# The experts' first unit of products, made inside the conditioned attention's last steps

### What is the reference?

```python
def _L0_cond2_ref(x, emb, ...):
    ...
    o = jnp.einsum('bhqk,bhkd->bhqd', attn, v)
    o = jnp.swapaxes(o, 1, 2).reshape(b, n, dim)
    return o + o @ W_out

def _L0_ffn_ref(hidden_states, gate_w, expert_gate_up, expert_down, shared_gate_up, shared_down, shared_gate_vec):
    def _silu_mul(gu, inter):
        return jax.nn.silu(gu[:, :inter]) * gu[:, inter:]
    x = hidden_states.reshape(-1, H)
    router_logits = x @ gate_w.T
    routing_probs = jax.nn.softmax(router_logits.astype(jnp.float32), axis=-1)
    topk_w, topk_idx = jax.lax.top_k(routing_probs, K)
    topk_w = topk_w / topk_w.sum(axis=-1, keepdims=True)
    combine = (jax.nn.one_hot(topk_idx, E, dtype=x.dtype) * topk_w[..., None]).sum(1)
    shared = _silu_mul(x @ shared_gate_up.T, SI) @ shared_down.T
    shared = shared * jax.nn.sigmoid(x @ shared_gate_vec.T)
    def step(acc, ew):
        w_gu, w_d, cw = ew
        h = _silu_mul(x @ w_gu.T, I)
        return (acc + h @ w_d.T * cw[:, None], None)
    sparse, _ = jax.lax.scan(step, acc0, (expert_gate_up, expert_down, combine.T))
    return (shared + sparse).reshape(orig_shape)

x = x + _L0_ffn_ref(_L0_cond2_ref(x, cond_2048[:, None, :], ...), ...)
```

### Which lines change?

Two PSUM banks, a silu buffer and some semaphores now belong to both blocks. In the attention's step 25 and behind it, TensorE issues unit 0's twelve products in pieces of 2, 3, 4 and 3, the last ones behind the last output product; ScalarE ends the attention with unit 0's silu. In the experts' block unit 0 has neither products nor silu. The softmax and routing pieces on VectorE, the exponential on ScalarE and the transposes of the routing weights stand later in the units.

```diff
@@ adaln_block: TensorE
+            def ffn_products(m, n):
+                for k in range(m, n):
+                    first_unit(pe, ffn, k, slice(0, HALF))
...
                         if 1 <= g <= QUADS:
                             values(g - 1)
+                        if g == QUADS:
+                            for kind, m in last[0:2]:
+                                pe.wait_ge(mx_done if kind == "score" else exp_done, m + 1)
+                            pe.wait_ge(ffn["gu_ready"], 1)
+                            pe.wait_ge(ffn["y_ready"], 4)
+                            ffn_products(0, 2)
...
                 if 1 <= g <= QUADS:
                     out_turned(g - 1)
+                if g == QUADS:
+                    ffn_products(2, 5)
...
+            ffn_products(5, 9)
             batch_product(B - 1)
+            ffn_products(9, 12)
@@ adaln_block: ScalarE, at its end
+            act.wait_ge(ffn["g_psum"], 1)
+            nc.scalar.activation(ffn["act_g0"], ffn["gu_bank"][0][:], ACT.Silu,
+                                 scale=1.0 / (WFS * YS)).then_inc(ffn["g_act"], 1)
@@ new helper
+def first_unit(pe, a, m, rows):
+    u, j, k = m // (3 * J), m // 3 % J, m % 3
+    w, y = ((a["w_hi"], a["y_hi"]), (a["w_hi"], a["y_lo"]), (a["w_lo"], a["y_hi"]))[k]
+    mm = pe.matmul(a["gu_bank"][u][:], w[:, 0, (u * J + j) * P:(u * J + j + 1) * P], y[:, j, rows],
+                   start=(m % (3 * J) == 0), stop=(m % (3 * J) == 3 * J - 1))
+    if m % (3 * J) == 3 * J - 1:
+        mm.then_inc(a[("g_psum", "u_psum")[u]], 1)
@@ ffn_block
-    CW_AT = 4
+    CW_AT = 6
...
-        act_g = sb("act_g", [P, 2, HALF])
+        act_g = (held["act_g0"], sb("act_g", [P, HALF])[:])
...
-        GB, UB, LB, MB = [ctx.enter_context(nc.psum_tensor(f"fb{i}", [P, HALF], F32))
-                          for i in range(4)]
+        GB, UB = held["gu_bank"]
+        LB, MB = [ctx.enter_context(nc.psum_tensor(f"fb{i}", [P, HALF], F32)) for i in range(2)]
@@ ffn_block: TensorE
                 if u:
                     pe.wait_ge(g_act, u)
-                product(GB, c, 0, hf, g_psum)
-                if u:
+                    product(GB, c, 0, hf, g_psum)
                     pe.wait_ge(prod_ready, u)
-                product(UB, c, J, hf, u_psum)
+                    product(UB, c, J, hf, u_psum)
@@ ffn_block: ScalarE
-            act.wait_ge(chain, 3)
-            nc.scalar.activation(ex[:].rearrange("p i e -> p (i e)"),
-                                 ex[:].rearrange("p i e -> p (i e)"), ACT.Exp).then_inc(exps, 1)
             for u in range(units):
-                act.wait_ge(g_psum, u + 1)
-                if u >= 2:
-                    act.wait_ge(prod_ready, u - 1)
-                nc.scalar.activation(act_g[:, u % 2, :], GB[:], ACT.Silu,
-                                     scale=1.0 / GS).then_inc(g_act, 1)
+                if u:
+                    act.wait_ge(g_psum, u + 1)
+                    if u >= 2:
+                        act.wait_ge(prod_ready, u - 1)
+                    nc.scalar.activation(act_g[u % 2], GB[:], ACT.Silu,
+                                         scale=1.0 / GS).then_inc(g_act, 1)
+                if u == 1:
+                    act.wait_ge(chain, 3)
+                    nc.scalar.activation(ex[:].rearrange("p i e -> p (i e)"),
+                                         ex[:].rearrange("p i e -> p (i e)"), ACT.Exp).then_inc(exps, 1)
@@ ffn_block: VectorE, in the loop over the units (what stood ahead of it is now in functions)
-                nc.vector.tensor_tensor(prod[:, u % 2, :], UB[:], act_g[:, u % 2, :],
+                nc.vector.tensor_tensor(prod[:, u % 2, :], UB[:], act_g[u % 2],
                                         ALU.mult).then_inc(prod_ready, 1)
+                if u == 0:
+                    last_rows()
...
                                         ALU.mult).then_inc(h_made, 1)
+                if u == 0:
+                    logits_in()
...
                                                op1=ALU.subtract).then_inc(lo_ready, 1)
-                if u < 3:
-                    routed(u + 1)
+                if u == 0:
+                    last_gate()
+                if u == 1:
+                    dve.wait_ge(exps, 1)
+                if 1 <= u < 5:
+                    routed(u - 1)
```

More of the change, by code:

```diff
@@ L1287, in adaln_block @@
         oT = sb("oT2", [P, J, NT])
-        free_bank = [ctx.enter_context(nc.psum_tensor(f"cb{i}", [P, HALF], F32))[:] for i in range(3)]
+        free_bank = [b[:] for b in ffn["gu_bank"]] + [ctx.enter_context(nc.psum_tensor("cb2", [P, HALF], F32))[:]]
         v_bank, x_bank, qk_bank = [ctx.enter_context(nc.psum_tensor(f"cb{i}", [P, HALF], F32))[:]
@@ L1842, in ffn_buffers @@
                                     "wf": [P, 2, 6 * P]},
-                 ("w_in", "wf_in0", "wf_in1", "gu_ready", "d_ready", "y_ready", "lg_read"))
+                 ("w_in", "wf_in0", "wf_in1", "gu_ready", "d_ready", "y_ready", "lg_read", "g_psum", "u_psum",
+                  "g_act"))
 def ffn_loads(sp, dram, a):
@@ L1901, in ffn_block @@
         y_ready, lg_read = held["y_ready"], held["lg_read"]
-        g_psum, g_act, u_psum, prod_ready = (sem(n) for n in ("g_psum", "g_act", "u_psum", "prod_ready"))
+        g_psum, g_act, u_psum, prod_ready = held["g_psum"], held["g_act"], held["u_psum"], sem("prod_ready")
         h_made, hi_ready, lo_ready, d_done = (sem(n) for n in ("h_made", "hi_ready", "lo_ready", "d_done"))
@@ L1989, in _ @@
                     pe.wait_ge(gu_ready, c + 1)
-                if u == 0:
-                    pe.wait_ge(y_ready, 4)
                 if u == 1:
@@ L2070, in routed, with logits_in, last_rows, last_gate @@
                                             ALU.mult).then_inc(cw_ready, 1)
[L2072 to L2087, removed]
+            def logits_in():
+                dve.wait_ge(lg_read, B - 1)
+                dve.wait_ge(lg_psum, 1)
+                link(nc.vector.tensor_copy(lg[:, TILES - TC:].rearrange("p i e -> p (i e)"),
+                                           LB[:, (TILES - TC) * E:TILES * E]), 1)
+                link(nc.vector.tensor_reduce(mx[:], lg[:], AX.X, ALU.max), 2)
+                link(nc.vector.tensor_tensor(ex[:], lg[:], over_experts(mx[:]), ALU.subtract), 3)
+            def last_rows():
+                dve.wait_ge(y_hi_ready, 1)
+                nc.vector.scalar_tensor_tensor(out=y_lo[:, :, last], in0=yT[:, :, last], scalar=YS,
+                                               in1=y_hi[:, :, last], op0=ALU.mult,
+                                               op1=ALU.subtract).then_inc(y_lo_ready, 1)
+            def last_gate():
+                dve.wait_ge(gate_ready, 1)
+                nc.vector.tensor_scalar(gate[:, last], gate[:, last], 0.5, 0.5, ALU.mult,
+                                        ALU.add).then_inc(gate_ready, 1)
+                link(nc.vector.memset(pr[:], -1.0), 4)
             for u in range(units):
@@ L2163, in program @@
         ffn["stored"] = stored
+        ffn["gu_bank"] = [late.enter_context(nc.psum_tensor(f"gu{i}", [P, HALF], F32)) for i in range(2)]
         ffn.update(y_hi=rows["x_hi"], y_lo=rows["x_lo"], w_hi=chunk[:, 0], w_lo=chunk[:, 1],
                    gate=gate_place[:, 0:NT],
+                   act_g0=again[:, 2 * J * NT + 4 * 6 * P:2 * J * NT + 4 * 6 * P + 2 * HALF].bitcast(F32),
                    lg=gate_place[:, NT:NT + TILES * E].rearrange("p (i e) -> p i e", e=E))
```

### Where does the old version spend its time?

The page is one execution under the profiler, slowest core; times in us unless marked ns, Lnnn a source line. Parts: engine busy times, 40 slices in busy tenths (PEclk is TensorE's granted clock), DMA queues, the critical chain, the costliest instruction groups (busy, mean ns, idle before and its releaser), DMA issues. The chain is left out here.

```text
span 1002.9 us, 37736 instructions
## 1 busy us (share of the span) xinstructions
PE 936.9 (93%) x15017; PEld 754.5 (75%) x15017; DVE 694.7 (69%) x2755; ACT 590.8 (59%) x2049; POOL 581.0 (58%) x1274
## 2 busy tenths in 40 slices
PE   3899999999999999998999999877898999999997
PEld 3799999999999999987888888644455566565654
DVE  5887777777777777775667677688872766566665
ACT  4666666666666666666777777757874333323232
POOL 2666766666666666665677766368203555565562
PEclk8555555555555555557999999999999999999999
DMA  9101111111111111113222231010000143333331
GB/s 368 49 14 25 25 25 25 20 19 25 25 25 24 22 17 25 25 35 93 72 73 73 73 127 41 21 41 1 2 2 17 51 130 113 111 123 119 125 111 43
DMA packets 79803, 58.99 MB, mean 59 GB/s; under 512 B 64886, under 2 KB 70776, under 8 KB 79116
## 3 DMA queue, kind: packets, MB, share of 16 engines
q1 hardware_dynamic: 78588, 56.45, 19.4%
q10 hardware_dynamic: 1040, 0.13, 0.1%
HBM read 47.33 MB, written 8.98 MB: 56 GB/s over the span
## 5 line engine op out<-in xcount | busy, mean ns | idle before, releaser
L577 POOL COPY gp<-hq 128x16 f16<-128x16 f16 x256 | 68.2, 266 | 153.3 <-DVE hq L541 153.2
L1960 PE MATMUL fb<-wq_part 128*128 128x512 f16 x672 | 154.3, 379 | 0.5 <-ACT act_g L2028 0.4
L617 POOL TENSOR_TENSOR q_part<-q_raw,q_part 128x64 f16<-128x64 f32 x237 | 112.8, 476 | 19.2
L352 PE MATMUL gq<-gp,wq_part 128*128 128x64 f16 x1422 | 120.6, 242 | 0.0
L280 PE MATMUL gr<-hq,w_one 128*128 128x4 f16 x2048 | 118.0, 166 | 0.0
L1960 PEld LDWEIGHTS fb<-wq_part 128*128 128x128 f16 x672 | 65.6, 98 | 68.7 <-issue 0.9
L336 PE MATMUL gq<-gp,raws 128*128 128x64 f16 x1440 | 115.3, 237 | 0.0
L2038 ACT ACTIVATE h_hi<-hT 128x512 f16<-128x512 f32 x56 | 35.3, 630 | 132.0 <-DVE hT L2103 132.0
L390 ACT ACTIVATE r_scan<-gr 128x8 f32<-128x8 f32 x256 | 46.3, 181 | 110.8 <-PE gr L280 110.7
L615 POOL CAST q_part<-q_raw 128x64 f16<-128x64 f32 x237 | 110.2, 465 | 0.4
L352 PEld LDWEIGHTS gq<-gp,wq_part 128*128 128x128 f16 x1422 | 94.5, 132 | 0.0
(11 more groups left out here) (289 smaller groups left out, 2752.3 us busy)
## 6 DMA issues: line engine op xcount, KB each, us to landing
wf_ffn<-in_wf SPq DMA_DIRECT2D x28, 384.0 KB, 3.1
kh<-k_kept SPq DMA_DIRECT2D x16, 480.0 KB, 3.5
k_kept<-k_made SPq DMA_DIRECT2D x59, 128.0 KB, 2.8
raw_attn<-in_pairs SPq DMA_DIRECT2D x8, 770.0 KB, 4.3
cw_of<-cw_rows SPq DMA_DIRECT2D x9, 512.0 KB, 3.6
shared<-in_wq SPq DMA_DIRECT2D x1, 2056.0 KB, 11.9
q_part<-in_wk SPq DMA_DIRECT2D x1, 2048.0 KB, 15.9
cw_of<-cw_rows SPq DMA_DIRECT2D x4, 448.0 KB, 3.6
```

The source lines that it names most:

```text
L352: mm = pe.matmul(q_bank[t % 2][:, 0:B * QB].rearrange("p (b t) -> p b t", b=B), wq_part[:, w, c, j * P:(j + 1) * P], gp[:, g, j, :, h * QB ...
L577: nc.gpsimd.tensor_copy(gp[:, :, :, :, t].rearrange("p q j b -> p q (j b)"), hq[:, nxt, :, 2::3]).then_inc(h_stored, 1)
L617: nc.gpsimd.tensor_tensor(q_part[:, 1, h, :, :, c], src, q_part[:, 0, h, :, :, c], ALU.subtract).then_inc(q_split, 1)
L1960: mm = pe.matmul(dst[:], w[:, c % 2, cols], y[:, j, halves[hf]], start=(n == 0), stop=(n == 3 * J - 1))
```

### What were the times without the change?

| what | value |
|---|---|
| median of 3 runs | 1005.19 us (1004.52 to 1008.53) |
| profiled execution, its own time | 1004.68 us |
| profiled execution, its span | 1002.9 us |
| TensorE busy | 936.9 us (93%) |
| VectorE busy | 694.7 us (69%) |
| ScalarE busy | 590.8 us (59%) |
| GpSimd busy | 581.0 us (58%) |
| gate and up products (L1960), 672 of them | 154.3 us busy, 0.5 us idle before them |
| down products (L1970), 448 of them | 76.4 us busy, 2.4 us idle before them |

### What did the forecast say?

TensorE was taken to bound the kernel where the change acts, though with holes. Removing 2.75 + 1.13 = 3.9 us, less 0.4 us in the tail, gave 3.5 us and a forecast of 1001.7 us, likely between 999.3 and 1004.4.

### What happened to the run time?

The edit hardly moved the run time (-0.44%).

| what | before | after |
|---|---|---|
| median | 1007.48 us (6 runs, 1004.52 to 1008.66) | 1002.74 us (6 runs, 1002.03 to 1003.87) |
| profiled execution, its own time | 1004.68 us | 1002.73 us |
| profiled execution, its span | 1002.9 us | 1000.9 us |
| TensorE's first instruction of the experts' block | 773.79 us | 774.24 us |
| the same, from the start of the last values product | 7.11 us | 7.12 us |

The ratio of the times is 0.9956, with a 95% interval of 0.9937 to 0.9976, so 2.4 to 6.3 us less. The lower half of the table separates the change from the rest. The last values product (the one that starts at 766.68 us before and at 767.12 us after) stands directly ahead of the first of the new products. From its start to the experts' block nothing was lost, 7.11 and 7.12 us. In the experts' block 2.40 us were won up to unit 8, and 2.4 us up to the end.

What follows compares the result with a forecast made beforehand.

Steps and rivals of the forecast that it cites:

- Nine products in TensorE's three waits of the attention's tail: Attention's tail: nine of unit 0's products need 2.07 us against 1.90 us of TensorE holes; 0.4 us charged with switches.
- The products taken off the experts' start: Experts' start: unit 0's twelve products leave it, removing 2.75 us.
- The last three products beside the last sum: Attention's end: the last three products, 0.69 us, run beside VectorE's last sum, 0.69 us, at no cost.
- The silu and its table load: Attention's end: unit 0's silu and its table load, 1.28 us, come when ScalarE is idle.
- VectorE has unit 0's rows done in time, so both waits of TensorE: Experts' start: VectorE finishes unit 0's rows before unit 1's products end, so waits of 0.39 + 0.74 = 1.13 us go.
- Up to three more table loads on ScalarE: Experts' block: tanh and exponential between silus add up to three 1.28 us loads, each ending before TensorE needs what follows.
- The routing result is needed at unit 10 only: Experts' block: the routing result, needed only at unit 10, can come two units later at no cost.
- The sum: Whole change: 2.75 + 1.13 = 3.9 us removed, less 0.4 us charged to the tail, is 3.5 us.
- The strongest way to slower: Tail and experts' block: 2.07 us of unhidden products plus 3.84 us of loads lose 5.9 us against 3.9; slower by over 0.5% 0.04.

### Why the time came out as it did

**The main cause.** Unit 0's twelve gate and up products, 2.59 us of TensorE's time where TensorE sets the pace, now run while TensorE would wait for the attention's last steps, and cost nothing there. From the attention's last product of weights and values to the experts' block it takes 7.12 us, as before (7.11 us); from TensorE's first instruction of that block to unit 8, called the experts' start below, it takes 32.18 us where it took 34.58 us. With all twelve products put behind the last output product the first stretch was 8.99 us, so TensorE's waits ahead of that product hide 1.87 us and the last sum the rest. The new order of VectorE's work is needed to keep this: with the early products and the old order the experts' start took 34.71 us, and nothing was left of the gain; with the new order alone it took 34.49 us, which is 0.09 us won.

**Nine products in TensorE's three waits of the attention's tail, 0.4 us charged: the term was mis-sized, it measured 0.01 us.** The forecast set 2.07 us of products against 1.90 us of waits. The pace of a product in a full unit is 2.59/12 = 0.216 us, so nine of them are 1.94 us, and the attention's own products behind them started within 0.01 us of where they started before.

**The products taken off the experts' start, 2.75 us: mis-sized by 0.16 us.** 2.75 us is the modelled length of twelve overlapping products to the last one's end; the next instruction starts 2.59 us behind the first. The last three products beside the last sum cost nothing, as forecast. The silu and its table load did come when ScalarE was idle: the load ran from 769.02 to 770.30 us, ahead of the products that the silu waits for.

**"VectorE has unit 0's rows done in time, so both waits of TensorE, 0.39 for the silu and 0.74 us for the rows' low half, go": this is the step that failed.** In the experts' start TensorE waited 1.98 us before and 2.02 us after, counted as what the units take above their pace of 3.90 us. The forecast had also read too little waiting before: by that count units 0 and 1 held 1.72 us and not 1.13, and the units did not follow each other back to back behind them, as unit 3 came 0.26 us late. After the change the wait for unit 0's silu was gone, as that silu ended at 771.27 us, ahead of the experts' block, but VectorE did not have unit 0's rows done in time: TensorE still waited 0.64 us for their low half, and 0.52 us for unit 2's. Three things stood behind that:

- In units 0 and 1, four of VectorE's operations with both inputs in SBUF lasted 1.06 to 1.64 us where 0.68 or 0.69 us is usual, because GpSimd was splitting the next weights at that time. With that split moved into the attention, the first three were back at 0.68 and 0.69 us and the fourth went from 1.32 to 1.08 us, the waits in front of units 2 and 3 were gone, and the experts' start took 30.88 us, 1.30 us less. The Trainium skill, page "SBUF — State Buffer", section "SBUF: two separate sides", says that the two engines share a pair of ports that one of them holds for a whole instruction, and that a VectorE operation with two SBUF inputs meets a GpSimd operation that reads SBUF there; the one that starts second is blocked. The trace agrees: each of the four started while a GpSimd operation ran and ended 0.54 or 0.55 us behind that operation's end.
- In units 2 and 3 the routing pieces, delayed by the change, stand between one unit's low half and the next unit's multiplication. Without them the experts' start took 0.42 us less. GpSimd has a part here too: unit 3's multiplication by its weights took 1.49 us beside it, 0.80 us above the usual, which by itself is more than the wait of 0.26 us in front of unit 5.
- Behind the routing piece in front of unit 4 stands a table load of 1.28 us ahead of unit 2's silu; with the routing pieces left out, VectorE waited 1.32 us for that silu. The load was not taken away in any run, so its part is read from the trace.

**Up to three more table loads on ScalarE, each ending in time: two came, and they cost nothing that shows in the changed kernel.** The page counts 2,051 ScalarE instructions where it had 2,049, and the tanh between two silus needed no load. But the silu behind the second load ends only 0.51 us ahead of VectorE's multiplication that needs it (784.92 and 785.43 us), and it became the limit there once the routing pieces were left out.

**The routing result is needed at unit 10 only: this held.** With the transposes of the routing weights two units later, in unit 6, the units from 7 on follow each other every 3.90 us.

**The sum.** Forecast: 3.5 us. Shown by the traces: 2.59 us of products, less 0.15 us because unit 1's first product starts 1.99 us into the experts' block where unit 0's started after 1.84 us, less 0.04 us of additional waits, less 0.01 us in the tail, is 2.39 us. The 0.15 us is GpSimd's as well: unit 1's first product waits for the low half of the last rows, the first of the four stretched operations, and with the split moved it started after 1.83 us. Two misses of opposite sign, the waits that stayed and the tail that cost nothing, partly cancel, and that the measured 1002.74 us lies only 1.0 us above the forecast 1001.7 us is in part luck.

**The strongest way to slower,** that nine products hide nowhere (2.07 us) and the table loads reach TensorE, did not happen. Its first half has nearly the right size: 1.87 us when all twelve products stand behind the last output product.

**What is not settled.** The medians differ by 4.7 us, with an interval of 2.4 to 6.3 us; the change's own stretch by 2.4 us. The kernel before, run again unchanged, gave times from 1003.94 to 1009.95 us, with a median of 1006.79 us, and its medians beside the other kernels were 1005.64 and 1004.86 us, nearer to 1002.74 us. Part of the 4.7 us is therefore likely this spread. TensorE's granted clock makes little of it: of the six executions after, three had a mean of 0.996 or 0.997 of full speed and took 1002.55 us in the median, three had 0.773 to 0.776 and took 1002.94 us. Why the long executions of the kernel before are long was not seen in a profile, nor whether the change makes them rarer.

### What carries over to other kernels?

Work of the next stage that is moved into the holes of a tail is worth its time only if the engine that consumes it is ready earlier as well: move the products and put the consumer's first operations ahead of its side work in the same step, since each by itself won 0.1 us or less here. Count a stage's waits as its length above its steady pace and ask for each which engine's program order or neighbour makes it; otherwise they come back one unit later. Before GpSimd is given work beside a VectorE chain that TensorE waits for, look at whether an earlier stage has room for it.

### What did the runs show of the hardware that was not expected?

Beside a GpSimd operation that reads SBUF, a VectorE operation with two inputs in SBUF (128x512, usually 0.69 us) took up to 1.64 us, while the multiplication whose one input is in PSUM stayed at 0.68 or 0.69 us through all kernels, also while GpSimd worked (774.31 us in the kernel after, beside a GpSimd operation from 774.24 to 774.86 us). The order decided who waited: where VectorE's operation started first, it kept its 0.69 us (786.16 us in the kernel after) and the GpSimd operation that started at 786.23 us took 1.15 us, where one of the same kind and size took 0.67 us at 778.25 us. A stretched operation costs time only where TensorE waits for VectorE: at 806.04 us one took 1.14 us, and the units went on every 3.90 us. A tanh between two silus loaded no table; an exponential between two silus cost two loads of 1.28 us.

TensorE's granted clock was 1.00, so 2.4 GHz, all through the first 500 us of the profile after, where it was 0.50 (1.2 GHz) from 100 to 400 us of the profile before, with TensorE busy 100% of that time in both. The stretch ahead of the last values product was not shorter for it (767.12 and 766.68 us).
